# Cross-attention of a perceiver block: the sign of a row maximum moved into the keys' constant row, and TensorE's work at other places in its order

### What does this kernel compute?

```python
def cross(q, k, v, mask):
    qm, km, vm = split_heads(q @ Wq.T + bq), split_heads(k @ Wk.T + bk), split_heads(v @ Wv.T + bv)
    scores = einsum('bnlh,bnph->bnlp', qm, km) / sqrt(32)
    scores = where(mask, scores, -1e8)
    out = einsum('bnlp,bnph->bnlh', softmax(scores), vm)
    return merge_heads(out) @ Wo.T + bo
x = x + cross(layernorm(x), ctx, ctx, mask)
x = x + self_attention(layernorm(x))
x = x + experts(layernorm(x))
```

### What was edited?

The keys' constant row holds -1 in place of 1, so the row maximum goes into the query row with its own sign; the instruction that changed the sign is gone, the reduce writes its result straight into the row's buffer, and the partial maxima have two buffers. A value group is due four tiles behind its last tile, not three. The sixteen fours, the turn and the outputs have other places; two fours of a head come after the turn of that round, not three.

```diff
-            sp.dma_start(scr["ones"].rearrange("o (p c) -> (o p) c", p=P), words(m["ones"][:])).then_inc(s["stored"], 16)
+            sp.dma_start(scr["minus"].rearrange("o (p c) -> (o p) c", p=P), words(m["ones"][:])).then_inc(s["stored"], 16)
...
-            nc.vector.memset(words(m["ones"][:]), 1.0).then_inc(s["ones"], 1)
+            nc.vector.memset(words(m["ones"][:]), -1.0).then_inc(s["ones"], 1)
...
-    LAG = 3
+    LAG = 4
     BEFORE, BEHIND = 0, 1
-    MAXIMA_AT = [(1, BEFORE), (5, BEFORE), (8, BEHIND), (11, BEFORE), (14, BEHIND), (20, BEFORE), (23, BEHIND), (29, BEFORE),
-                 (32, BEHIND), (38, BEFORE), (41, BEFORE), (44, BEHIND), (50, BEFORE), (54, BEFORE), (57, BEFORE), (62, BEFORE)]
-    TURN_AT, OUT_AT = (53, BEHIND), (10, BEFORE)
+    MAXIMA_AT = [(2, BEFORE), (5, BEFORE), (6, BEHIND), (12, BEFORE), (15, BEHIND), (21, BEFORE), (24, BEHIND), (30, BEFORE),
+                 (33, BEFORE), (33, BEHIND), (39, BEFORE), (42, BEHIND), (48, BEFORE), (51, BEHIND), (57, BEFORE), (60, BEHIND)]
+    TURN_AT, OUT_AT = (56, BEFORE), (6, BEFORE)
     BEGUN = sum(at > TURN_AT for at in MAXIMA_AT)
...
-                    mx=([P, QB, WIDE], F32), top=([P, QB], F32), row=([P, QB, 2], F32), o=([P, S], F32), den=([P, 2, QB], F32))
+                    mx=([P, 2, QB, WIDE], F32), row=([P, QB, 2], F32), o=([P, S], F32), den=([P, 2, QB], F32))
...
-                                               accum_out=m["mx"][:, qb, c:c + 1]).then_inc(s["looked"], 1)
+                                               accum_out=m["mx"][:, n % 2, qb, c:c + 1]).then_inc(s["looked"], 1)
                 if idx == QUADS - 1:
                     dve.wait_ge(s["looked"], (n + 1) * QUADS)
-                    nc.vector.tensor_reduce(m["top"][:], m["mx"][:], AX_X, ALU.max).then_inc(s["topped"], 1)
-                    dve.wait_ge(s["topped"], n + 1)
-                    nc.vector.tensor_scalar(m["row"][:, :, 1], m["top"][:], -1.0, None, ALU.mult).then_inc(s["maxed"], 1)
+                    nc.vector.tensor_reduce(m["row"][:, :, 1], m["mx"][:, n % 2], AX_X, ALU.max).then_inc(s["maxed"], 1)
```

More of the change, by code:

```diff
@@ L398, in cross_attention @@
     with ExitStack() as ctx:
-        s = semaphores_again(nc, ctx, "xa", "early ones rows0 rows bias scored p sum_pool sum_dve pv found looked topped maxed turned row folded given out_read inv "
+        s = semaphores_again(nc, ctx, "xa", "early ones rows0 rows bias scored p sum_pool sum_dve pv found looked maxed turned row folded given out_read inv "
                              "in0 in1 hi lo vprod vout vs0 vs1 q0 q1 qm0 qm1 km0 km1 v00 v01 v10 v11 k0 k1 k2 k3 k4")
@@ L468, in _ @@
                     load_leading(1)
-                    sp.dma_start(words(m["k"][3 * XD + 1:ROWS_K, 0]), scr["ones"][:, 0:QLEN]).then_inc(s["rows0"], 16)
+                    sp.dma_start(words(m["k"][3 * XD + 1:ROWS_K, 0]), scr["minus"][:, 0:QLEN]).then_inc(s["rows0"], 16)
                     load_k(0)
@@ L477, in _ @@
                     load_v(0, 0)
-            sp.dma_start(words(m["k"][3 * XD + 1:ROWS_K, 1:KRING]), scr["ones"].rearrange("o (s c) -> o s c", s=KRING - 1)).then_inc(s["rows"], 16)
+            sp.dma_start(words(m["k"][3 * XD + 1:ROWS_K, 1:KRING]), scr["minus"].rearrange("o (s c) -> o s c", s=KRING - 1)).then_inc(s["rows"], 16)
             load_k(1)
@@ L1549, in perceiver_kernel @@
         "bias16": nc.dram_tensor("scr_bias16", [NB, CTX], BF16).ap(),
-        "ones": nc.dram_tensor("scr_ones", [1, CTX], F32).ap(),
+        "minus": nc.dram_tensor("scr_minus", [1, CTX], F32).ap(),
         "sq": nc.dram_tensor("scr_sq", [2, NB, SH * SD, S], F32).ap(),
```

### What does the profiler show before the change?

How to read it: one execution, slowest core, us unless ns; L and a number is a source line. 1 busy time by engine, 2 the same in 40 slices (tenths; PEclk the granted TensorE clock), 3 DMA queues, 4 the chain that set the end, 5 groups by cost and what they waited for, 6 DMA issues and landing times. The chain is left out here.

```text
span 1916.1 us, 24652 instructions; the slowest of 8 cores (1900.7 to 1916.1 us)
## 1 busy us (share of the span) xinstructions
PE 1727.1 (90%) x9270; PEld 1019.9 (53%) x9270; DVE 1211.6 (63%) x1302; ACT 979.2 (51%) x1565; POOL 835.6 (44%) x398
## 2 busy tenths in 40 slices
PE   4999789999999999999999999997979984499998
PEld 2788567773333333333333333334856663378887
DVE  4576534445777777777777777725438755677776
ACT  2343233335666666666666666673315531166675
POOL 0000000005888898888899988871015511000000
PEclk8999989998999999999999999997989986699999
DMA  5799997558554344545444445311733405069995
GB/s 173 230 274 292 286 206 214 178 171 186 115 111 104 90 92 110 121 105 120 105 105 93 92 107 121 77 50 44 246 99 101 132 1 187 16 198 333 333 329 197
DMA packets 171098, 294.15 MB, mean 154 GB/s; under 512 B 14114, under 2 KB 92578, under 8 KB 157602
## 3 DMA queue, kind: packets, MB, share of 16 engines
q1 hardware_dynamic: 170980, 292.58, 54.8%
HBM read 231.37 MB, written 61.16 MB: 153 GB/s over the span
## 5 line engine op out<-in xcount | busy, mean ns | idle before, releaser
L697 DVE CUSTOM_DVE_ANT_0 ps<-ps,xa_bias 128x2048 f32<-128x2048 f32 x256 | 588.7, 2299 | 279.5 <-PE ps L515 279.5
L685 POOL TENSOR_TENSOR xa_sums<-xa_p,xa_sums 128x1024 f32<-128x1024 f32 x294 | 698.4, 2375 | 79.3 <-ACT xa_p L664 43.5
L664 ACT ACTIVATE xa_p<-ps 128x512 f32<-128x512 f32 x1024 | 543.5, 598 | 266.0 <-PE ps L558 264.3
L574 PE MATMUL ps<-xa_p,xa_v 128*32 128x512 f32 x2048 | 378.3, 614 | 0.0
L576 PE MATMUL ps<-xa_p,xa_ones 128*32 128x512 f32 x704 | 373.9, 614 | 0.0
L558 PE MATMUL ps<-xa_q,xa_k 98*128 98x512 f32 x1024 | 348.1, 439 | 1.0 <-ACT xa_q L634 0.7
L558 PEld LDWEIGHTS ps<-xa_q,xa_k 98*128 98x128 f32 x1024 | 168.3, 190 | 267.5 <-ACT xa_p L664 221.1
L685 POOL TENSOR_TENSOR xa_sums<-xa_p 128x1024 f32<-128x1024 f32 x16 | 38.1, 2381 | 467.7 <-ACT xa_p L664 467.7
L515 PE MATMUL ps<-xa_km,xa_qm 32*128 32x512 f32 x1024 | 130.8, 500 | 23.5 <-DVE xa_mx L697 23.5
L595 PE MATMUL ps<-w_wv_hi,xa_k 128*128 128x512 f32 x512 | 131.6, 400 | 20.3 <-DVE xa_k L716 20.3
L1491 DVE TENSOR_TENSOR ex_w_lo<-m_parts,ex_w_hi 128x2048 fp32r<-128x2048 f32 x64 | 146.0, 2283 | 2.2 <-ACT ex_w_hi L1464 2.2
(11 more groups left out here) (202 smaller groups left out, 2335.8 us busy)
## 6 DMA issues: line engine op xcount, KB each, us to landing
m_parts<-in_w_gate_up SPq DMA_DIRECT2D x64, 1024.0 KB, 7.7
xa_k<-scr_k SPq DMA_DIRECT2D x192, 256.0 KB
c_raw<-in_ctx SPq DMA_DIRECT2D x32, 1024.0 KB, 11.8
xa_km<-scr_k SPq DMA_DIRECT2D x64, 256.0 KB, 5.9
scr_v<-xa_p SPq DMA_DIRECT2D x16, 1024.0 KB, 5.7
xa_v<-scr_v SPq DMA_DIRECT2D x32, 512.0 KB, 8.8
scr_k<-proj_khi SPq DMA_DIRECT2D x15, 1024.0 KB, 10.1
scr_k<-proj_klo SPq DMA_DIRECT2D x15, 1024.0 KB, 14.0
```

The source lines that it names most:

```text
L574: nc.tensor.matmul(g["ps"][j * XD:(j + 1) * XD, O, :], m["v"][:, n % 2, tile, :], weights(n, tile), start=(group == 0), stop=(tile + 3 >= ...
L664: nc.scalar.activation(m["p"][:, pair % RING, tile % 2 * BANK:(tile % 2 + 1) * BANK], g["ps"][:, SCORES + slot_of["score", n, tile] % SBAN ...
L685: nc.gpsimd.tensor_tensor(mine, m["p"][:, pair % RING, :], mine if i > 1 else m["p"][:, (n * PAIRS + on_pool[n][0]) % RING, :], ALU.add).t ...
L697: nc.vector.tensor_tensor_reduce(out=products, in0=products, in1=m["bias"][:, c].rearrange("p r x -> p (r x)"), scale=1.0, scalar=-3.0e38, ...
```

### What were the times without the change?

| what | value |
|---|---|
| time, median of 3 runs | 1915.84 us (1915.81 to 1916.71) |
| the profiled execution's own time | 1917.89 us |
| its span on the slowest core | 1916.1 us |
| spans of the eight cores | 1900.7 to 1916.1 us |
| TensorE busy | 1727.1 us (90%) |
| VectorE busy | 1211.6 us (63%) |
| ScalarE busy | 979.2 us (51%) |
| GpSimd busy | 835.6 us (44%), nearly all of it in the cross-attention |

### What did the forecast say?

TensorE's time per cross-attention head, fifteen times, was taken as the bound. Turn 0.9 plus scores 0.2 less fours' waits 0.5 gave 0.6 us a head, about 9 us in fifteen heads: 1907 us, range 1899 to 1915.

### Did it help?

The edit cost 2.5% of the run time.

The changed kernel takes 1965.4 us at the median against 1916.3 us for the kernel before, each from its runs on the same chip: a ratio of 1.0254 (95% interval 1.0230 to 1.0277), 49 us slower.

The account below looks back on a forecast made before the run.

Parts of the forecast that it names:

- term for the fours' waits: TensorE's waits for VectorE at (33, before) and (33, behind): 0.6 and 1.5 us, 0.5 us a head more than before.
- the wait ahead of the turn: TensorE waiting for VectorE's row: sign change gone, 1.1 us a head shrinks to 0.2, 0.9 us a head saved.
- The order of work: Cross-attention heads on TensorE: 0.9 + 0.2 - 0.5 = 0.6 us a head less, about 9 us in fifteen heads.
- fewer scores cut in two: TensorE's runs of scores in a head: fewer are cut in two, worth perhaps 0.2 us.
- The rival named: Outputs at tile 6: TensorE waits for GpSimd's fold some 1.2 us in every head, 1922 us; a small chance.
- The slower outcome: Whole kernel slower than before: chance 0.11, with GpSimd falling behind at the outputs named as the way, 1922 us.

### Why was the prediction wrong?

It said 1907 us and faster; the measured time is 1965.4 us and 2.5% slower.

- **The main cause.** Two "fours" of a head (four matmuls each, whose results VectorE has to look at before the next four may be written) stand on either side of one value group, at tile 33. TensorE waits 0.58 us for VectorE ahead of the first and, 3 us later, 1.46 us ahead of the second. From there the granted clock is 0.50 for about 10 us in most heads, TensorE at 1.2 in place of 2.4 GHz (a low stretch, in what follows), and the head takes 58.0 us. Heads with the same work at full clock took about 53.7 us (53.66 with one four moved). With that one four moved away the kernel took 1.0063 of the time before in place of 1.0254; with the second wait cut to 0.6 us by useless matmuls, 1.0138; with the pair kept and the outputs put back to their old place, 1.0293, the clock falling behind the pair in every head. With the outputs there and the one four moved as well, it took 0.9978. These last two kernels differ in the place of one four alone, so the pair costs by itself.
- **The second cause.** The outputs of the head before (sixteen short matmuls), now at tile 6, with the four next to them, also bring the clock down behind them more than at their old place: in 54 of 112 heads where the pair is away, for up to 14 us, against 41 heads and 3.4 us each with the outputs put back as well. That step took the kernel from 1.0063 to 0.9978. In the changed kernel itself it cost nothing that shows, since putting the outputs back alone made it no faster (1.0293 against 1.0254).
- **The step that failed.** The prediction priced the longer of the two waits at its length, 1.5 us, in its term for the fours' waits (0.5 us a head more than before), and took every duration behind it at full clock. The length was right (1.46 us, and 2.0 us a head in all against 1.5 before); the price was over 4 us more, by the 58.0 us of a head with the low stretch and the 53.7 us of one without. Nothing in the sum was a clock. The trace of the kernel before held a hint: there the clock fell in 37 of 112 heads, in 36 of them behind the outputs, and a head with such a stretch took 55.66 us against 54.13.
- **The turn.** Forecast for the wait ahead of the turn (the matmuls that make the row maxima a row of the queries): 0.9 us a head saved, with a wait of 0.2 us left. Measured: no wait is left, and the sign change taken out alone, at the old places, took 1.24 us off a head and the kernel to 0.9895 of the time before. The mechanism held; the term was a little small.
- **The order of work.** Forecast: 0.6 us less a head in all. Heads of the changed order without a low stretch took 53.66 us with the one four moved, 0.47 less than the 54.13 of before, and 53.39 us with the outputs put back too. So the sum was near in size at full clock, but in part by luck, since its terms missed in opposite directions. The sign change alone at the old places gave heads of 52.89 us, so the new places and the later value groups cost 0.5 to 0.8 us a head even at full clock, where the forecast had 0.3. Its 0.2 us for fewer scores cut in two did not appear: in full-clock heads of core 0 TensorE is busy for 51.53 us before, and for 51.40 and 51.67 us in two heads with the one four moved. The new order, not the sign, made this change a loss.
- **GpSimd.** The rival named was a wait for GpSimd's fold at the outputs in every head, 1922 us (its own 1.2 us in fifteen heads on top of 1907 would be 1925). In one head of the changed kernel the fold ended at 841.6 us and the outputs started at 842.8; in the whole loop of that core TensorE waited for the fold once, 0.6 us. The slower outcome came by another way. The margin was thin all the same: where the one four was moved and the heads were shorter, TensorE waited ahead of the outputs in 81 of 112 heads, 0.2 us at the median.
- **What a page says of it.** The Trainium skill, in "TensorE: Matmul & The Clock Gate", section "A second HAM failure mode: psum-queue depth-cycling", tells of a kernel whose engine idles briefly between groups of matmuls, often enough that its clock swings between the two levels. This case's trace agrees: the low level follows idle times of 0.58 and 1.46 us, in 94 of the 112 heads of the changed kernel and in all 112 with the outputs put back.

What stays open is what makes the pair worse than one wait. A single wait of 1.47 us, put into the old order with no other wait just ahead, brought low stretches in 18 of 112 heads, all under 4 us. Its time stayed where it was (0.9998), but there the turn also waited 0.8 us a head less. That kernel differs from the changed one in its turn and its value groups too; a single wait in the new order was not tried. In the new order three waits of 0.6 us a head, 3 us apart, brought none. Why the outputs do more harm at tile 6 than at their old place is not shown either. The short wait ahead of them may take part, as with the one four moved the clock fell behind the outputs in 44 of the 81 heads with such a wait and in 10 of the other 31; it is not needed, as at their old place the clock fell behind them without one.

### What carries over to other kernels?

On an engine that is nearly always busy, price an idle time by what the granted clock does behind it and not by its length alone: here 1.46 us of waiting cost over 5 us (the wait, and the 4 us more of a head with the low stretch), and 0.9 us of useless matmuls in its place were a gain (1.0138 against 1.0254 of the time before). When a list of places is packed, prefer several waits of about 0.6 us, which brought no fall of the clock here even 3 us apart, to one of 1.5 us right behind another. Try the parts of a change apart: the sign alone took the kernel to 0.9895, the sign with its new places to 1.0254. And read the granted clock of single stretches, since TensorE was busy for 10.00 of 10.00 us at either level here, with 37 matmuls in them at the low one and 66 at the high one.

### What was not expected of the hardware?

- The same wait of 1.46 us in the changed kernel left the clock alone in some of the first heads of a core and brought it down alike in all later ones (core 0: none behind the waits that end at 524 and 581 us, 3.4 us low behind the one at 639 us, then about 10 us low in each of eleven heads). In those first three heads it fell behind the outputs. The heads settled at 58.0 us. Why they settle is not shown.
- The sign change, four numbers a partition, took 1.22 to 1.60 us before and 0.32 to 0.42 us in most heads of the kernel that has the old order with one four moved, so that a single long wait arises. VectorE and GpSimd (start, us) in the kernel before:

```profile
814.73 1.23 DVE L704 TENSOR_SCALAR xa_row<-xa_top 128x4 f32<-128x4 f32 x1
```

```profile
813.57 2.36 POOL L685 TENSOR_TENSOR xa_sums<-xa_p,xa_sums 128x1024 f32<-128x1024 f32 x1
```

and in that kernel:

```profile
819.48 0.36 DVE L704 TENSOR_SCALAR xa_row<-xa_top 128x4 f32<-128x4 f32 x1
```

```profile
817.43 2.38 POOL L685 TENSOR_TENSOR xa_sums<-xa_p,xa_sums 128x1024 f32<-128x1024 f32 x1
```

In both it ends within 0.04 us of GpSimd's addition (815.96 and 815.93, 819.84 and 819.81), wherever in that addition it began; in all 240 sign changes of the loop in these two traces the two ends lie that close. The reduce ahead of it takes 0.17 us in the midst of one. The Trainium skill, in "SBUF — State Buffer", section "Who interferes with whom", has `tensor_scalar` among the operations that can take a port pair shared with GpSimd and be held until the other's instruction ends. The trace agrees, by these ends. So what the sign change cost was GpSimd's rest of an addition, and its removal was worth more than the 0.17 us that it takes ahead of the loop, where GpSimd adds nothing.
